# One of four sums per step moves from VectorE to GpSimd in a 30-step row-wise recurrence

## The chip, the cores and the metric

The kernel runs on all 8 cores of one Trainium2 chip. Each core works on 8 of the 64 graphs, with no exchange between cores. The metric is the device time of the slowest core, in microseconds, as a median of runs. One core has TensorE (PE: matmuls and transposes, writes PSUM), VectorE (DVE), ScalarE (ACT: activation functions), GpSimd (POOL) and SyncE (SP: here it only issues transfers). Each engine runs its own list of instructions in order, and waits on semaphores for the others.

## The reference

The input x is 64 graphs of 128 rows by 128 channels. A short graph layer comes first, then a recurrence of 30 steps on each row:

```
x = x + gnn(layernorm(x), adj)          # masks of 4 relations, two einsums, bias
h = layernorm(x)
30 times:
    h = h + 0.01 * tanh(h)
    h = h * sigmoid(h)                  # silu
    h = layernorm(h) * ln_w + ln_b
    h = h @ W.T + b
x = x + h
```

## The kernel before

A core's 8 graphs are taken as 4 duos (j = 0 to 3) of 2 graphs, so that one elementwise instruction covers 128 partitions by 256 columns in fp32. Two duos make a wave (w = 0, 1), which shares one computation of the reciprocal roots.

H holds 100·h. A step i does the following, and each engine does it for all duos before it goes to the next kind of work:

- ScalarE makes T = tanh(H/100) for duos 0 to 3 (L363).
- The sum U = H + T is made in one of two ways. For duos 0 and 3 (`SUM_BY_PE`) TensorE adds them in PSUM by two products with the identity (L652, L656). For duos 1 and 2 (`SUM_BY_DVE`) VectorE adds them into SBUF (L541).
- ScalarE makes G = silu(U/100) for duos 0 to 3 (L368).
- VectorE takes the statistics of G (L398, four times), and from them the reciprocal root of each graph in three small instructions a wave (L416, L423, L427).
- TensorE transposes G (L661), ScalarE copies the transposed G to SBUF (`g_t`, L372), and TensorE multiplies it by the folded weight (L667, graphs in the order 0, 3, 5, 1, 2, 4, 7, 6). An fp32 product shows as two matmul records.
- The result is scaled by the root and gets the bias row: for six graphs VectorE does both (L557, graphs 0, 1, 2, 4, 7, 6). For graphs 3 and 5 (`BY_ACT`) ScalarE scales (V, L380) and GpSimd adds the bias (L309). Graph 3 is the second of duo 1, graph 5 the second of duo 2. The next step's tanh of duo 2 so waits for GpSimd's sum on graph 5.

The lists of all engines are written out by hand in this order. The semaphores of the part around the change are `tanh_ready[j]` (raised by L363), `sum_ready[j]` (raised by whoever makes the sum, awaited by the silu L368) and `silu_ready[j]` (awaited by the statistics and the transposes). GpSimd's list in a step holds only the two sums of L309.

Of the kernel before, what the change touches and what calls it, by code (L numbers as in the profile page):

```python
# [28 lines left out]
ALU = mybir.AluOpType  # L29
# [67 lines left out]
BY_ACT = (3, 5)  # L97
PRODUCTS = (0, 3, 5, 1, 2, 4, 7, 6)

SUM_BY_DVE = (1, 2)  # L100
SUM_BY_PE = (0, 3)

N_WEIGHT_DMAS = 2
# [3 lines left out]
def build(nc, x, adj_t, gw, vectors, fw, out):  # L107
    ctx = ExitStack()
    with ctx:
        def sb(name, shape, dt=FP32):  # L110
            return ctx.enter_context(nc.sbuf_tensor(name, shape, dt))
# [4 lines left out]
        def sems(name, n):  # L116
            return [sem(f"{name}{i}") for i in range(n)]
# [31 lines left out]
        H = sb("H", [P, DUOS, DUO, P])  # L149
        V = sb("V", [P, DUOS, DUO, P])  # L150
        T = sb("T", [P, DUOS, DUO, P])
        U = sb("U", [P, DUOS, DUO, P])
# [11 lines left out]
        def blocks(t):  # L164

            return t.rearrange("p (g k) -> p g k", k=BLOCK)
# [62 lines left out]
        tanh_ready = sems("tanh_ready", DUOS)  # L229
        sum_ready = sems("sum_ready", DUOS)  # L230
# [15 lines left out]
        @block.sync  # L246
        def _(sp):
            load(sp, x_in, x, (0, 1), x_loaded[0])
            load(sp, x_in, x, (1, 2), x_loaded[1])
            load(sp, x_in, x, (2, 4), x_loaded[2])  # L250
            sp.dma_start(gw_sb[:], gw).then_inc(gw_loaded, 16)
            sp.dma_start(rows[:], vectors.rearrange("(a k) c -> a k c", a=1).to_broadcast([P, 4, P])).then_inc(
                weights_loaded, 16)
            sp.dma_start(fw_sb[:], fw).then_inc(weights_loaded, 16)
            for w in range(WAVES):
                for j in range(w * PER_WAVE, (w + 1) * PER_WAVE):
                    sp.wait_ge(o_ready[j], 1)
                for g in BY_ACT:
                    if g // WAVE == w:
                        sp.wait_ge(biased[g], STEPS)  # L260
                sp.dma_start(out[:, w * WAVE:(w + 1) * WAVE, :].rearrange("p (j g) c -> p j g c", g=DUO),
                             o_sb[:, w * PER_WAVE:(w + 1) * PER_WAVE]).then_inc(stored, 16)
            sp.wait_ge(stored, 16 * WAVES)


        @block.gpsimd
        def _(pool):
            nc.gpsimd.memset(ident[:], 0.0).then_inc(zeroed, 1)
            nc.gpsimd.memset(factors[:], 0.0).then_inc(zeroed, 1)
            nc.gpsimd.memset(coefs[:], 0.0).then_inc(zeroed, 1)  # L270
            pool.wait_ge(zeroed, 3)
            nc.gpsimd.affine_select(out=ident[:], in_=ident[:], compare_op=ALU.not_equal, fill=1.0, base=0,
                                    pattern=[[-1, P]], channel_multiplier=1).then_inc(ident_ready, 1)

            for w in range(WAVES):
                nc.gpsimd.memset(blocks(factors[:, w])[:, :, ONE_AT], 1.0)
            for i, factor in enumerate(ROOT_FACTORS):
                for k, c in enumerate(IN_POWERS):
                    last = nc.gpsimd.memset(blocks(coefs[:, i])[:, :, 3 * k], c * factor * math.sqrt(P))
            last.then_inc(scan_ready, 1)  # L280

            pool.wait_ge(adj_loaded[2], 16)
            nc.gpsimd.tensor_copy(adj_b[:, PER_WAVE:], adj_in[:, PER_WAVE:]).then_inc(adj_cast[2], 1)

            def with_bias(j):
                nc.gpsimd.tensor_tensor(xg[:, j], x_in[:, j], gb_row.unsqueeze(1).to_broadcast([P, DUO, P]),
                                        ALU.add).then_inc(xg_ready[j], 1)

            pool.wait_ge(weights_loaded, 16 * N_WEIGHT_DMAS)
            for loaded in x_loaded:  # L290
                pool.wait_ge(loaded, 16)
            for j in range(PER_WAVE):
                with_bias(j)
            nc.gpsimd.tensor_tensor(fw_w[:], fw_sb[:], lnw_row, ALU.mult).then_inc(fw_scaled, 1)
            nc.gpsimd.tensor_tensor(fw_b[:], fw_sb[:], lnb_row, ALU.mult).then_inc(fw_scaled, 1)
            for j in range(PER_WAVE, DUOS):
                with_bias(j)

            pool.wait_ge(b_raw_ready, 1)
            for j in range(DUOS):  # L300
                pool.wait_ge(x1_ready[j], 1)
                nc.gpsimd.tensor_tensor(x1b[:, j], x1[:, j], b_raw[:].unsqueeze(1).to_broadcast([P, DUO, P]),
                                        ALU.add).then_inc(x1b_ready[j], 1)

            def add_bias(i, g):
                j, e = divmod(g, DUO)
                final = i == STEPS - 1
                pool.wait_ge(scaled[g], i + 1)
                nc.gpsimd.tensor_tensor((o_sb if final else H)[:, j, e], V[:, j, e],  # L309
                                        x1b[:, j, e] if final else b_row[:], ALU.add).then_inc(biased[g], 1)  # L310

            pool.wait_ge(b_row_ready, 1)
            for i in range(STEPS):
                for g in BY_ACT:
                    add_bias(i, g)

# [74 lines left out]
        def _(dve):  # L391
# [147 lines left out]
            def add_tanh(i, j):  # L539
                dve.wait_ge(tanh_ready[j], i + 1)  # L540
                tt(U[:, j], H[:, j], T[:, j], ALU.add).then_inc(sum_ready[j], 1)  # L541
# [22 lines left out]
            for i in range(STEPS):  # L564
                n = FIRST_STEP + i
                for j in SUM_BY_DVE:
                    add_tanh(i, j)
# [144 lines left out]
```

## Time and profile before

| | value |
|---|---|
| median of 3 runs | 170.99 us (170.4 to 171.27) |
| the profiled execution | 170.89 us |
| its span on the slowest core (core 2) | 169.0 us |
| spans of the 8 cores | 167.2 to 169.0 us |
| granted TensorE clock in the stretch of the 30 steps | 1.00 of full |
| DVE busy in the span | 153.6 us (91%) |
| ACT busy in the span | 140.1 us (83%) |
| POOL busy in the span | 36.7 us (22%) |

The span runs from the first to the last instruction of a core. Busy shares count how long an engine had an instruction under way; two instructions of one engine overlap in the trace by a part of their length, since the next one starts while the last one drains. So the distance from start to start says what an instruction costs its engine, and its end says when others can go on. All times below are in microseconds from the span's start on core 2 unless another core is named.

### The profile page before, as it was taken

How to read it: one execution, taken by the hardware profiler on the slowest of the kernel's cores; microseconds unless marked ns; L12 is line 12 of the kernel's file. 1: busy time of each engine (PE TensorE's matmuls, PEld its weight loads, DVE VectorE, ACT ScalarE, POOL GpSimd, SP SyncE). 2: the span in 40 equal slices, each digit the busy share in tenths (PEclk: the TensorE clock that was granted, in tenths of full speed). 3: DMA queues.
4: the chain of work that ended last, by engine and by line, in shares of the span. 5: the costliest groups of instructions: out<-in, count | busy, mean ns of one | idle time of the engine just before them, and what ended most of it. 6: DMA issues, size and time to landing. Idle time of an engine off the chain costs nothing.

```text
span 169.0 us, 3780 instructions; the slowest of 8 cores (167.2 to 169.0 us)
## 1 busy us (share of the span) xinstructions
PE 162.7 (96%) x1106; PEld 142.5 (84%) x1106; DVE 153.6 (91%) x601; ACT 140.1 (83%) x441; POOL 36.7 (22%) x101
## 2 busy tenths in 40 slices
PE   7599999999999999999999999999999999999992
PEld 7489898878888888888888888888888888988882
DVE  1299979999999999999999999999999999999993
ACT  4148518999999999999999999999999999999991
POOL 4073061112222221112222222111122222221112
PEclk9969999999999999999999999999999999999998
DMA  3900000000000000000000000000000000000003
GB/s 102 273 14 0 6 0 0 2 6 0 0 2 4 0 0 0 2 6 0 0 0 4 2 2 0 4 0 0 0 6 0 2 0 0 4 2 0 0 4 124
DMA packets 1604, 2.40 MB, mean 14 GB/s; under 512 B 176, under 2 KB 816, under 8 KB 1584
## 3 DMA queue, kind: packets, MB, share of 16 engines
q1 hardware_dynamic: 1152, 1.64, 3.0%
q10 hardware_dynamic: 432, 0.52, 1.2%
q8 instruction: 9, 0.15, 0.4%
q14 instruction: 11, 0.09, 0.2%
HBM read 1.64 MB, written 0.52 MB: 13 GB/s over the span
## 4 chain that ended last, share of the span: by engine, by line
DVE 44%; ACT 29%; issue 11%; PE 9%; DMA 4%; ACTq 1%; DVEq 0%
DVE st L398 26%; ACT T L363 19%; DVE root L427 9%; ACT V L380 5%; ACT G L368 5%; PE ps L605 4%; DVE factors L416 4%; DMA adj_in<-in_adj 4%; DVE factors L423 3%; PE ps L611 3%; PE ps L593 2%; DVE H L557 2%; DVE H L506 1%; DVE o_sb L557 1%; ACTq L379 0%
## 5 line engine op out<-in xcount | busy, mean ns | idle before, releaser
L667 PE MATMUL ps<-w_eff,g_t 128*128 128x128 f32 x480 | 64.4, 287 | 0.0
L667 PEld LDWEIGHTS ps<-w_eff,g_t 128*128 128x128 f32 x480 | 59.0, 190 | 1.9
L557 DVE SCALAR_TENSOR_TENSOR H<-ps,root,b_row 128x128 f32<-128x128 f32 x174 | 50.3, 345 | 0.8
L309 POOL TENSOR_TENSOR H<-V,b_row 128x128 f32<-128x128 f32 x58 | 26.4, 455 | 111.1 <-ACT V L380 111.0
L398 DVE BATCH_NORM_STATS2 st<-G 128x6 f32<-128x256 f32 x120 | 45.2, 424 | 4.2 <-ACT G L368 0.2
L363 ACT ACTIVATE T<-H 128x256 f32<-128x256 f32 x120 | 43.2, 407 | 4.1 <-DVE H L506 3.5
L656 PE MATMUL ps<-T,ident 128*128 128x256 f32 x120 | 37.6, 395 | 0.0
L652 PE MATMUL ps<-H,ident 128*128 128x256 f32 x120 | 35.9, 381 | 0.1
L372 ACT COPY g_t<-ps 128x256 f32<-128x256 f32 x120 | 35.9, 396 | 0.0
L661 PE MATMUL ps<-ident,G 128*128 128x128 f32 x240 | 32.2, 277 | 0.0
L661 PEld LDWEIGHTS ps<-ident,G 128*128 128x128 f32 x240 | 27.6, 140 | 4.7
L380 ACT ACTIVATE V<-ps,root 128x128 f32<-128x128 f32 x60 | 22.0, 367 | 10.3 <-DVE root L427 8.8
L656 PEld LDWEIGHTS ps<-T,ident 128*128 128x128 f32 x120 | 20.2, 189 | 7.6 <-ACT T L363 6.2
L541 DVE TENSOR_TENSOR U<-H,T 128x256 f32<-128x256 f32 x60 | 22.6, 417 | 0.1
L368 ACT ACTIVATE G<-ps 128x256 f32<-128x256 f32 x60 | 22.4, 374 | 0.0
L652 PEld LDWEIGHTS ps<-H,ident 128*128 128x128 f32 x120 | 18.5, 190 | 4.0 <-DVE H L506 0.5
L368 ACT ACTIVATE G<-U 128x256 f32<-128x256 f32 x60 | 21.3, 404 | 0.0
L427 DVE TENSOR_TENSOR_SCAN root<-factors,coefs 128x64 f32<-128x64 f32 x64 | 18.3, 286 | 0.0
L611 PE MATMUL ps<-zeros 128*128 128x128 f32 x64 | 11.0, 348 | 3.1 <-DMA adj_in<-in_adj 2.1
L611 PEld LDWEIGHTS ps<-zeros 128*128 128x128 f32 x64 | 10.6, 260 | 3.4 <-DMA adj_in<-in_adj 2.3
L416 DVE TENSOR_SCALAR factors<-st 128x16 f32<-128x16 f32 x64 | 11.3, 177 | 0.2
L423 DVE TENSOR_SCALAR factors<-factors 128x40 int32<-128x40 int32 x64 | 11.1, 173 | 0.0
(46 smaller groups left out, 61.2 us busy)
## 6 DMA issues: line engine op xcount, KB each, us to landing
out<-o_sb SPq DMA_DIRECT2D x2, 256.0 KB, 2.1
adj_in<-in_adj ACTq DMA_DIRECT2D x2, 128.0 KB, 4.7
x_in<-in_x SPq DMA_DIRECT2D x2, 128.0 KB, 4.5
x_in<-in_x SPq DMA_DIRECT2D x1, 256.0 KB, 6.7
adj_in<-in_adj ACTq DMA_DIRECT2D x1, 256.0 KB, 6.9
gw_sb<-in_L_gnn_weight SPq DMA_DIRECT2D x1, 256.0 KB, 7.1
rows<-in_vectors SPq DMA_DIRECT2D x1, 256.0 KB, 6.0
fw_sb<-in_L_ffn_W SPq DMA_DIRECT2D x1, 64.0 KB, 7.0
```

The lines of the kernel that those rows point to most:

```text
L363: nc.scalar.activation(T[:, j], H[:, j], ACT.Tanh, scale=1.0 / HSCALE).then_inc(tanh_ready[j], 1)
L368: nc.scalar.activation(G[:, j], source, ACT.Silu, scale=1.0 / HSCALE).then_inc(silu_ready[j], 1)
L372: nc.scalar.copy(g_t[:, j], gt_ps[j]).then_inc(gt_ready[j], 1)
L380: nc.scalar.activation(V[:, j, e], result_ps(g), ACT.Copy, scale=root_of(g)).then_inc(scaled[g], 1)
L398: nc.vector.bn_stats(st[:, j], src[:, j].rearrange("p g c -> p c g")).then_inc(stats_ready[j // PER_WAVE], 1)
L427: nc.vector.tensor_tensor_scan(root[:, w], factors[:, w], coefs[:, factor_of(n)], 0.0, ALU.mult, ALU.add).then_inc(root_op[w], 1)
L557: done = stt(out=(o_sb if final else H)[:, j, e], in0=result_ps(g), scalar=root_of(g), in1=x1b[:, j, e] if final else b_row[:], op0=ALU.mu ...
L611: nc.tensor.matmul(warm_ps, zeros[:], zeros[:], start=True, stop=True)
L652: nc.tensor.matmul(u_ps[j], ident[:], H[:, j], start=True, stop=False)
L656: nc.tensor.matmul(u_ps[j], ident[:], T[:, j], start=False, stop=True).then_inc(sum_ready[j], 1)
L661: last = nc.tensor.transpose(gt_ps[j][:, e], G[:, j, e], ident[:])
L667: nc.tensor.matmul(result_ps(g), g_t[:, j, e], w_eff[:], start=True, stop=True).then_inc(product_ready[g], 1)
```

## The change

The sum of duo 2 goes from VectorE's list to GpSimd's. It stands there ahead of the step's two bias sums, and waits for the tanh of duo 2. Nothing else is changed; the same semaphore is raised by the other engine.

```diff
-SUM_BY_DVE = (1, 2)
+SUM_BY_DVE = (1,)
+SUM_BY_POOL = (2,)
 SUM_BY_PE = (0, 3)
@@ in the list of GpSimd
+            def add_tanh(i, j):
+                pool.wait_ge(tanh_ready[j], i + 1)
+                nc.gpsimd.tensor_tensor(U[:, j], H[:, j], T[:, j], ALU.add).then_inc(sum_ready[j], 1)
+
             pool.wait_ge(b_row_ready, 1)
             for i in range(STEPS):
+                for j in SUM_BY_POOL:
+                    add_tanh(i, j)
                 for g in BY_ACT:
                     add_bias(i, g)
```

VectorE, from the last result of a step to the third statistics of the next, before:

```order
L557 SCALAR_TENSOR_TENSOR H<-ps,root,b_row 128x128 [waits root_op1,product_ready6]
L541 TENSOR_TENSOR U<-H,T 128x256 [waits tanh_ready1]
L541 TENSOR_TENSOR U<-H,T 128x256 [waits tanh_ready2]
L398 BN_STATS st<-G 128x6 [waits silu_ready0]
L398 BN_STATS st<-G 128x6 [waits silu_ready1]
L398 BN_STATS st<-G 128x6 [waits silu_ready2]
```

The same place after; the line numbers are 7 higher, since the file has 7 more lines:

```order
L564 SCALAR_TENSOR_TENSOR H<-ps,root,b_row 128x128 [waits root_op1,product_ready6]
L548 TENSOR_TENSOR U<-H,T 128x256 [waits tanh_ready1]
L405 BN_STATS st<-G 128x6 [waits silu_ready0]
L405 BN_STATS st<-G 128x6 [waits silu_ready1]
L405 BN_STATS st<-G 128x6 [waits silu_ready2]
```

One sum, the one that waits for the tanh of duo 2, is gone between the sum of duo 1 and the first statistics.

GpSimd, two steps in the middle of the recurrence, after (before, only the four rows `H<-V,b_row` stand there):

```order
L315 TENSOR_TENSOR U<-H,T 128x256 [waits tanh_ready2]
L310 TENSOR_TENSOR H<-V,b_row 128x128 [waits scaled3]
L310 TENSOR_TENSOR H<-V,b_row 128x128 [waits scaled5]
L315 TENSOR_TENSOR U<-H,T 128x256 [waits tanh_ready2]
L310 TENSOR_TENSOR H<-V,b_row 128x128 [waits scaled3]
L310 TENSOR_TENSOR H<-V,b_row 128x128 [waits scaled5]
```

The new sum stands behind the bias sum of graph 5 of the step before, and ahead of that of graph 3 of its own step.

## Rows read from the trace of the kernel before

**Rows 1.** The page: busy us (share of the span) x instructions, by engine.
```profile
PE 162.7 (96%) x1106; PEld 142.5 (84%) x1106; DVE 153.6 (91%) x601; ACT 140.1 (83%) x441; POOL 36.7 (22%) x101
```

**Rows 2.** Chain of waits over one step; start us, us, what.
```profile
94.99 0.29 ACT V L380
95.28 0.28 issue
...
95.99 0.72 ACT T L363 x2
96.71 0.28 ACT G L368
...
97.01 1.10 DVE st L398 x3
...
99.68 0.29 ACT V L380
```

**Rows 3.** Timeline of ScalarE in that step; start us, us, engine, line, operation, xcount.
```profile
94.99 0.37 ACT L380 ACTIVATE V<-ps,root 128x128 f32<-128x128 f32 x1 [0.28 <-DVE root L427]
...
95.99 0.42 ACT L363 ACTIVATE T<-H 128x256 f32<-128x256 f32 x1
96.31 0.40 ACT L363 ACTIVATE T<-H 128x256 f32<-128x256 f32 x1
96.62 0.36 ACT L368 ACTIVATE G<-ps 128x256 f32<-128x256 f32 x1
...
97.19 0.40 ACT L368 ACTIVATE G<-U 128x256 f32<-128x256 f32 x1
97.50 0.38 ACT L368 ACTIVATE G<-ps 128x256 f32<-128x256 f32 x1
...
98.29 0.41 ACT L372 COPY g_t<-ps 128x256 f32<-128x256 f32 x1
```

**Rows 4.** Timeline of GpSimd in that step, graph 5's bias sum.
```profile
95.44 0.46 POOL L309 TENSOR_TENSOR H<-V,b_row 128x128 f32<-128x128 f32 x1 [0.20 <-ACT V L380]
```

**Rows 5.** Timeline of VectorE in that step.
```profile
96.12 0.41 DVE L541 TENSOR_TENSOR U<-H,T 128x256 f32<-128x256 f32 x1
96.45 0.42 DVE L541 TENSOR_TENSOR U<-H,T 128x256 f32<-128x256 f32 x1
...
97.69 0.42 DVE L398 BATCH_NORM_STATS2 st<-G 128x6 f32<-128x256 f32 x1
```

**Rows 6.** GpSimd's 128x256 sums: duration ns min/median/max, first and last start.
```profile
L302 POOL TENSOR_TENSOR x1b<-x,b_raw x4: 722/726/733, 21.2 to 23.2; 128x256 f32<-128x256 f32 x4
L286 POOL TENSOR_TENSOR xg<-x_in,rows x4: 722/746/846, 10.1 to 13.4; 128x256 f32<-128x256 f32 x4
```

**Rows 7.** Timeline, first step: ScalarE's tanh of duo 3 behind VectorE's first H.
```profile
25.35 0.34 DVE L506 TENSOR_SCALAR H<-x,st,root 128x128 f32<-128x128 f32 x1
...
25.72 0.42 ACT L363 ACTIVATE T<-H 128x256 f32<-128x256 f32 x1
```

**Rows 8.** Timeline of TensorE around that step.
```profile
94.39 0.39 PE L667 MATMUL ps<-w_eff,g_t 128*128 128x128 f32 x2
...
96.16 0.38 PE L656 MATMUL ps<-T,ident 128*128 128x256 f32 x1
...
97.08 0.38 PE L656 MATMUL ps<-T,ident 128*128 128x256 f32 x1
...
98.53 0.60 PE L667 MATMUL ps<-w_eff,g_t 128*128 128x128 f32 x3
```

**Rows 9.** Timeline of VectorE: the result of graph 1 in that step.
```profile
94.82 0.35 DVE L557 SCALAR_TENSOR_TENSOR H<-ps,root,b_row 128x128 f32<-128x128 f32 x1
```

**Rows 10.** Timeline before the steps: GpSimd beside VectorE's masks, core 2.
```profile
13.39 0.28 DVE L466 TENSOR_SCALAR mask<-adj_b 128x512 f16<-128x512 f16 x1
...
13.40 0.85 POOL L286 TENSOR_TENSOR xg<-x_in,rows 128x256 f32<-128x256 f32 x1
```

**Rows 11.** The same place on core 0.
```profile
11.76 0.27 DVE L466 TENSOR_SCALAR mask<-adj_b 128x512 f16<-128x512 f16 x1
...
11.73 0.88 POOL L286 TENSOR_TENSOR xg<-x_in,rows 128x256 f32<-128x256 f32 x1 [0.72 <-DMA fw_sb<-in_L_ffn_W]
```

**Rows 12.** Timeline of VectorE beside GpSimd's first xg, core 2 (10.11 to 10.88).
```profile
10.22 0.75 DVE L453 TENSOR_SCALAR part<-x_in,st,root 128x128 f16<-128x128 f32 x1
10.89 0.96 DVE L460 TENSOR_TENSOR part<-xn,part 128x256 f16<-128x256 f32 x1
```

## Prediction

> **What bounds the kernel now.** I read three views, in this order. First the busy line [rows 1]: TensorE, VectorE and ScalarE are all over 80% busy and GpSimd is at 22%. That says the change takes work from a full engine to an idle one, but not whether the full engine is late anywhere. Second the chain of waits over one step [rows 2]: it is a loop. From one ScalarE scaling V of graph 5 (94.99) to the next (99.68) it is 4.69 us, and 30 such steps are 141 of the span's 169 us. In the loop, ScalarE scales graph 5, there are 0.28 us that the chain calls issue, then tanh of duos 2 and 3, silu of duo 0, the statistics and roots on VectorE, and V again. The sum of duo 2 isn't in it. Third the timelines of that step [rows 3 to 5], which say what the 0.28 us are: V of graph 5 ends at 94.99 + 0.37 = 95.36, GpSimd's bias sum runs from 95.44 to 95.90, and the tanh of duo 2 starts at 95.99. So GpSimd is already on the loop with that sum, 0.08 us behind ScalarE and 0.09 us ahead of it.
>
> Every term below is a slack read from these timelines. They have two decimals, so each slack is good to about 0.01 us, and 0.01 us a step is 0.3 us in the end.
>
> **What the change takes away.** VectorE loses its second sum, which starts 0.33 us after the first (96.12, 96.45) and ends at 96.87 [rows 5]. What is late next? The first statistics, at 97.01, needs the silu of duo 0, which ends at 96.62 + 0.36 = 96.98 [rows 2, 3]. VectorE has already been idle for 0.14 us then; with the sum gone it is idle from 96.53 and waits for the same silu. That silu stands behind four tanh in ScalarE's list, at 96.62, right behind the tanh of duo 3 at 96.31, with the same 0.31 us that the next pair of 128x256 instructions has (97.19, 97.50) [rows 3]. Nothing of that waits for VectorE's sums. The gain from the removed 0.33 us is 0.
>
> **What it adds.** 30 sums of 128x256 on GpSimd. The trace has no H + T on GpSimd, but it has eight fp32 sums of the same size and two SBUF inputs: 0.72 to 0.73 us beside little VectorE work, up to 0.85 us, and 0.88 us on another core, beside VectorE's masks [rows 6, 10, 11]. I take 0.73. GpSimd is free: its last bias sum ended at 95.90 and the next one is not due until 99.5, so nothing queued behind the new sum is late. The question is only when the silu of duo 2 can start:
>
> - tanh of duo 2 ends: 95.99 + 0.42 = 96.41 (96.40 with rounding) [rows 3]
> - GpSimd starts 0.08 behind a ScalarE end [rows 3, 4]: 96.48
> - the sum: 0.73, so it ends at 97.21
> - ScalarE starts behind another engine's end by 0.03 (25.69 to 25.72) [rows 7]: 97.24
>
> The silu of duo 2 starts at 97.19 today, because ScalarE gets to it then and not because of its sum, ready since 96.87. The new sum is late by 0.05 us. With the bounds of the sum's duration, 0.72 to 0.88, the silu is 0.04 to 0.20 late. Also, ScalarE would wait in a place where it ran through; behind its other wait in the step, the tanh of duo 2, the next start came 0.32 instead of 0.31 us later and the instruction took 0.42 instead of 0.40 [rows 3], so some 0.01 to 0.02 may come on top.
>
> **What the 0.05 us costs.** Two ways lead from this silu back into the loop.
>
> - By VectorE: the third statistics starts at 97.69, since it is third in line. Its silu ends at 97.19 + 0.40 = 97.59, plus 0.03 is 97.62. There is 0.07 us of slack, more than 0.05. Cost 0. If the silu were late by more, the excess comes in each step.
> - By ScalarE and TensorE: the silu of duo 3 (97.50) and the four copies move with it. They were paced by the sum of duo 3 on TensorE, which ends at 97.46 and is 0.04 behind [rows 3, 8], so they move by about 0.05, perhaps 0.07 with the restart. The products follow the copies (copy of duo 2 ends at 98.70, its product starts at 98.80 [rows 3, 8]) and then run back to back through the next step's sum of duo 0. That sum's last matmul starts at 96.16, ends at 96.54, and ScalarE could take it at 96.58 where it gets there at 96.62. Slack 0.04. So the silu of duo 0 is 0.01 to 0.03 late. But this way goes round only every second step: late silu 2 of step i delays silu 0 of step i+1, that delays the tanh of duo 2 of step i+2. Half of it counts: 0.005 to 0.015 us a step.
>
> A side branch: the result of graph 1 on VectorE (94.82) starts 0.04 behind the end of its product (94.39 + 0.39 = 94.78) [rows 8, 9], so all of VectorE's results move by 0.05. The last of them frees the tanh of duo 3; it starts at 96.31, the sum of duo 1 starts right behind that last result, at 96.12, one start-to-start distance of about 0.26 after it, so that result starts at 95.86, ends at 96.20 and could be taken at 96.23. Slack 0.08. Cost 0.
>
> Sum: 29 steps (in the first the sum is needed no earlier than in the others, but nothing has piled up) by 0.005 to 0.015 is 0.15 to 0.45 us; I take 0.2. The profiled execution was 170.89 us, 0.10 under the median, so against the median I forecast 170.99 + 0.2 = 171.2 us: no change that can be told. What a measurement of this kernel tells from no change is about 0.5%, 0.85 us or 0.03 us a step.
>
> **Rivals.**
>
> *The two engines shut each other out (slower).* GpSimd's sum starts at 96.48 while VectorE's sum of duo 1 still runs to 96.53. Before the steps such overlaps cost something: a conversion on VectorE takes 0.75 beside GpSimd's xg, VectorE's sum after it 0.96, where its sums of 128x256 in the steps take 0.42 [rows 12, 5]; and GpSimd's xg takes 0.85 and 0.88 beside the masks [rows 10, 11]. Where VectorE was first, GpSimd's end came at VectorE's end plus 0.58: 13.67 to 14.25, and 12.03 to 12.61. An undisturbed sum is 0.73, so the first 0.15 us of it don't need what VectorE holds. For the new sum: 96.53 + 0.58 = 97.11, ahead of the 97.21 by which it ends anyway. So I expect no cost, with 0.10 to spare. Were the whole sum to start only behind VectorE's, with a lag of 0.08, it would end at 96.61 + 0.73 = 97.34, the silu would start at 97.37, 0.18 late; less the 0.07 of slack that is 0.11 us a step, 3.2 us, 174.2. A delay of 0.10 instead of 0.05 is where it begins to be measurable: 0.03 by VectorE, 0.03 by TensorE. Chance 0.28 for anything from there up; most of it at 0.03 to 0.06 us a step, 172 to 173 us.
>
> The Trainium skill says of this (SBUF — State Buffer, Who interferes with whom) that a VectorE instruction with two SBUF inputs contends with a GpSimd instruction that reads SBUF, and that whichever starts first has the shared pair for its whole length. The rows on the masks agree that the later one is held until the first ends; taken from a start at 96.48 without the 0.15 us, that rule would give an end at 96.53 + 0.73 = 97.26 and a silu 0.10 late, or 0.03 us a step.
>
> *VectorE was the bound after all (faster).* At 91% busy it could be. For it speaks the share; against it, that it waits for the silu of duo 0 in every step, 0.14 us, with the removed sum right ahead of that wait. If a start of that silu followed VectorE's pace, for instance since the tanh of duo 3 waits for its last result, the change still wouldn't help, for that result stands ahead of the removed sum. The price could be no more than 0.03 us a step from smaller effects such as fewer simultaneous accesses: 170.1. Chance 0.07.
>
> *The whole of the longer duration is paid.* 0.73 against 0.42 us is 0.31 a step, 9.3 us, 180.3. It needs the sum to be on the loop in every step; ScalarE does 0.57 us of other work between (silu of duos 0 and 1), so at most 0.2 can be late. Under 0.01, left out.
>
> **How the numbers follow.** My forecast, 0.65: within 0.5%, likeliest 171.2, its own range 170.5 to 171.8. Slower by over 0.5%: 0.28, from the first rival. Faster by over 0.5%: 0.07, from the second. The range of 8 in 10 reaches down to the lower end of the measurement of no change, 170.5, and up into the first rival, to 172.7, which is 0.06 us a step.
>
> **What would show it.** In the profile of the changed kernel: GpSimd's U<-H,T with a median of about 0.73 us, starting 0.08 behind the tanh of duo 2; the silu of duo 2 starting 0.83 to 0.85 us behind the end of that tanh instead of 0.78, with a short idle time of ScalarE ahead of it; VectorE idle for nearly 0.5 us ahead of the first statistics; the period of a step 4.69 to 4.70. GpSimd's sum at 0.80 or more, or VectorE's statistics of duo 2 waiting for the silu in most steps, would make the forecast wrong on the slow side. A silu of duo 0 starting less than 0.31 us behind the tanh of duo 3, or a period under 4.67, would mean that a way through VectorE was missed.

## The result, and the profile after

Over 20 runs of each kernel the median is 171.59 us for the changed kernel and 170.67 us for the one before; the ratio is 1.0049, 95% interval 1.003 to 1.0067. The ratio leaves out two of the changed kernel's runs (184.26 and 173.85 us) that fell in a second, slower state of the chip; by it the change costs 0.84 us. That is on the edge of what the prediction called no change that can be told, but the interval lies above 1: the kernel is slower. The forecast was 171.2 us, in the range of 170.5 to 172.7.

The page of the changed kernel; compare [rows 1]. Columns of the lower lines: line, engine, operation, out<-in, count, busy us and mean ns, idle time ahead and who ended it. The last line is that of the statistics in the kernel before.

```profile
span 170.3 us, 3780 instructions; the slowest of 8 cores (167.7 to 170.3 us)
PE 163.6 (96%) x1106; PEld 141.5 (83%) x1106; DVE 144.5 (85%) x571; ACT 141.3 (83%) x441; POOL 58.5 (34%) x131
...
L405 DVE BATCH_NORM_STATS2 st<-G 128x6 f32<-128x256 f32 x120 | 45.3, 423 | 13.9 <-ACT G L375 13.9
...
L315 POOL TENSOR_TENSOR U<-H,T 128x256 f32<-128x256 f32 x30 | 22.0, 733 | 18.8 <-ACT T L370 18.8
...
L398 DVE BATCH_NORM_STATS2 st<-G 128x6 f32<-128x256 f32 x120 | 45.2, 424 | 4.2 <-ACT G L368 0.2
```

VectorE lost 9.1 us of busy time, and its idle time ahead of the statistics went from 4.2 to 13.9 us, ended by ScalarE's silu. That is 0.46 us a step, where it was 0.14: the removed sum left idleness behind. GpSimd gained 21.8 us.

One step of the timeline, on core 0 of the changed kernel (start us, us); compare [rows 3 to 5]:

```profile
95.44 0.37 ACT L387 ACTIVATE V<-ps,root 128x128 f32<-128x128 f32 x1 [0.28 <-DVE root L434]
...
96.43 0.42 ACT L370 ACTIVATE T<-H 128x256 f32<-128x256 f32 x1
...
96.93 0.72 POOL L315 TENSOR_TENSOR U<-H,T 128x256 f32<-128x256 f32 x1 [0.59 <-ACT T L370]
...
97.69 0.42 ACT L375 ACTIVATE G<-U 128x256 f32<-128x256 f32 x1
...
100.13 0.37 ACT L387 ACTIVATE V<-ps,root 128x128 f32<-128x128 f32 x1 [0.27 <-DVE root L434]
```

The tanh of duo 2 ends at 96.85, GpSimd starts at 96.93, ends at 97.65, and the silu starts at 97.69: 0.84 us behind the end of the tanh, where it was 0.78. Over the steps the silu of duo 2 starts 1.253 us behind the start of the tanh of duo 2, before 1.200 (medians of the trace). So the silu is 0.05 us late, as worked out, and GpSimd's sum has the median of 0.726 us.

What is a step worth? Measured from one V of graph 5 to the next, the median step is 4.696 us, 0.009 to 0.013 more than before on every core. Over 29 steps that is 0.3 us. But the 29 steps together take 137.10 us against 136.17 (medians of the eight cores), 0.93 us more. The rest is in two single steps, on all eight cores alike: one of 4.81 us (the sixth) and one of 5.20 us (the 22nd). Before, no step but the second differs from the median by 0.03 us; that one takes 4.99 us, and it stays long after the change (5.00 to 5.01). Here is the long one on core 2, first ScalarE, then VectorE:

```profile
122.01 0.37 ACT L387 ACTIVATE V<-ps,root 128x128 f32<-128x128 f32 x1 [0.28 <-DVE root L434]
...
126.07 0.37 ACT L387 ACTIVATE V<-ps,root 128x128 f32<-128x128 f32 x1
127.21 0.37 ACT L387 ACTIVATE V<-ps,root 128x128 f32<-128x128 f32 x1 [0.77 <-DVE root L434]
...
125.67 0.29 DVE L434 TENSOR_TENSOR_SCAN root<-factors,coefs 128x64 f32<-128x64 f32 x1
125.88 0.16 DVE L430 TENSOR_SCALAR factors<-factors 128x40 int32<-128x40 int32 x1
126.42 0.35 DVE L564 SCALAR_TENSOR_TENSOR H<-ps,root,b_row 128x128 f32<-128x128 f32 x1 [0.38 <-issue]
126.69 0.42 DVE L434 TENSOR_TENSOR_SCAN root<-factors,coefs 128x64 f32<-128x64 f32 x1
```

The word issue is what matters here: VectorE's result of graph 0 starts 0.35 us late, with its data ready (the root ended at 125.96, and ScalarE used the same root for V at 126.07) and nothing that it waits for. The scan behind it makes the next root, which V of graph 5 needs. It is pushed beside GpSimd's bias sum (126.51 to 126.96) and takes 0.42 instead of 0.28 us. The 0.35 and these 0.14 us are the 0.50 us of the long step.

### The profile page after: what moved, and what is told of

Same layout as the page of the kernel before. It is cut to its first block, busy times and chain, and to the rows that moved or that the text cites. A ratio compares the mean times of both kernels' runs of the same rounds, so it can differ in the third digit from the quotient of the medians.

```text
span 170.3 us, 3780 instructions; the slowest of 8 cores (167.7 to 170.3 us)
## 1 busy us (share of the span) xinstructions
PE 163.6 (96%) x1106; PEld 141.5 (83%) x1106; DVE 144.5 (85%) x571; ACT 141.3 (83%) x441; POOL 58.5 (34%) x131
## 4 chain that ended last, share of the span: by engine, by line
DVE 44%; ACT 30%; issue 11%; PE 9%; DMA 4%; ACTq 1%; DVEq 0%
DVE st L405 25%; ACT T L370 19%; DVE root L434 9%; ACT G L375 5%; ACT V L387 5%; PE ps L612 4%; DVE factors L423 4%; DMA adj_in<-in_adj 4%; DVE factors L430 3%; PE ps L618 3%; PE ps L600 2%; DVE H L564 2%; DVE H L513 1%; DVE o_sb L564 1%; ACTq L386 0%
## 5 line engine op out<-in xcount | busy, mean ns | idle before, releaser
L405 DVE BATCH_NORM_STATS2 st<-G 128x6 f32<-128x256 f32 x120 | 45.3, 423 | 13.9 <-ACT G L375 13.9
L663 PE MATMUL ps<-T,ident 128*128 128x256 f32 x120 | 36.9, 389 | 0.0
L668 PE MATMUL ps<-ident,G 128*128 128x128 f32 x240 | 33.6, 283 | 0.0
L668 PEld LDWEIGHTS ps<-ident,G 128*128 128x128 f32 x240 | 27.0, 141 | 6.6
L315 POOL TENSOR_TENSOR U<-H,T 128x256 f32<-128x256 f32 x30 | 22.0, 733 | 18.8 <-ACT T L370 18.8
L375 ACT ACTIVATE G<-U 128x256 f32<-128x256 f32 x60 | 23.1, 413 | 0.0
L434 DVE TENSOR_TENSOR_SCAN root<-factors,coefs 128x64 f32<-128x64 f32 x64 | 18.8, 294 | 0.0
L548 DVE TENSOR_TENSOR U<-H,T 128x256 f32<-128x256 f32 x30 | 12.4, 415 | 0.1
```

Source lines behind the costliest of these rows:

```text
L375: nc.scalar.activation(G[:, j], source, ACT.Silu, scale=1.0 / HSCALE).then_inc(silu_ready[j], 1)
L405: nc.vector.bn_stats(st[:, j], src[:, j].rearrange("p g c -> p c g")).then_inc(stats_ready[j // PER_WAVE], 1)
L434: nc.vector.tensor_tensor_scan(root[:, w], factors[:, w], coefs[:, factor_of(n)], 0.0, ALU.mult, ALU.add).then_inc(root_op[w], 1)
L663: nc.tensor.matmul(u_ps[j], ident[:], T[:, j], start=False, stop=True).then_inc(sum_ready[j], 1)
L668: last = nc.tensor.transpose(gt_ps[j][:, e], G[:, j, e], ident[:])
```

## The experiments

The theory after the result: VectorE's program comes in pieces, and at the end of a piece VectorE can stand still for some 0.35 us. Removing 30 instructions moved the later ones, and so moved the end of a piece onto an instruction that the loop waits for. The rival was that the two engines shut each other out in those steps, or that GpSimd's own longer program did it. A ratio below is always to the kernel before, with its 95% interval.

**VectorE's instructions back at their old numbers.** The changed kernel and a 128x1 memset in each step:

```diff
                 for j in SUM_BY_DVE:
                     add_tanh(i, j)
+                nc.vector.memset(pad[:], 0.0)
```

> The changed kernel, with a 128x1 memset on VectorE in each step at the place of the removed sum, so that every later VectorE instruction stands at the same number in its program as before the change. Theory (most of the 0.8 us of the change is two single steps, 0.50 and 0.11 us longer on every core, since VectorE's program is fetched in pieces and the end of a piece fell on the instruction that the step waits for): both long steps are gone, the period stays at 4.696 us (median) against 4.685 before, and the time is 29 x 0.010 = 0.3 us over before, ratio 1.002. Rival (the long steps come from GpSimd and VectorE shutting each other out, or from GpSimd's own longer program): both remain, ratio 1.005, as measured for the change.

Measured: ratio 0.9996 (0.9975 to 1.0018). The sixth and the 22nd step are no longer long on any core (the second still is, 5.02 us); median step 4.696 to 4.700, the 29 steps 136.53 us. GpSimd's part is as in the changed kernel, so the two long steps are not its doing. What it does cost is 136.53 less 136.17, 0.36 us, and that is below what this comparison can tell from nothing.

**The old kernel at the new numbers.** Two 128x1 memsets on VectorE, ahead of all its work:

```diff
             nc.vector.memset(zeros[:], 0.0).then_inc(zeros_ready, 1)
+            nc.vector.memset(pad[:, 0:1], 0.0)
+            nc.vector.memset(pad[:, 1:2], 0.0)
```

> The kernel before, with two 128x1 memsets on VectorE at its start, where it waits for the first transfer; all its later instructions stand two places further on, so that the scaled result of graph 0 in step 21 stands where it stands in the changed kernel. Theory of the fetched pieces: one step near the 21st is about 0.5 us longer on every core, all others stay at 4.685 us, ratio 1.002 to 1.003 with the sum of duo 2 still on VectorE. Rival (it needs GpSimd's sum): no long step, ratio 1.000.

Measured: ratio 1.0042 (1.0025 to 1.006), from two instructions of 0.06 us in a place where VectorE is idle. The median step is 4.685 to 4.689 as before, but two steps, the fifth and the 21st, are 5.17 to 5.19 us, on every core. I had expected one. The timeline of VectorE on core 7 at the first and at the second of them:

```profile
47.01 0.16 DVE L426 TENSOR_SCALAR factors<-factors 128x40 int32<-128x40 int32 x1
47.56 0.35 DVE L560 SCALAR_TENSOR_TENSOR H<-ps,root,b_row 128x128 f32<-128x128 f32 x1 [0.39 <-issue]
...
122.53 0.16 DVE L426 TENSOR_SCALAR factors<-factors 128x40 int32<-128x40 int32 x1
123.07 0.35 DVE L560 SCALAR_TENSOR_TENSOR H<-ps,root,b_row 128x128 f32<-128x128 f32 x1 [0.38 <-issue]
```

Counted from 0 over all records of VectorE, waits included, the late instructions are numbers 187 and 571; in the changed kernel, 187 (0.13 us late) and 571 (0.35 us late). 571 less 187 is three times 128. The slower time of the changed kernel comes thus mostly from where its VectorE list stands (0.6 of the 0.93 us of the trace), with no part of its arithmetic in it.

**The removal alone.** The kernel before, with no sum of duo 2 on any engine (the silu of duo 2 takes the tanh alone: that sum is left out of the computation), and the 128x1 memset in its place:

```diff
-SUM_BY_DVE = (1, 2)
+SUM_BY_DVE = (1,)
+NO_SUM = (2,)
```

> The kernel before without the sum of duo 2 on any engine (its silu is taken from tanh alone, so this part of the computation is left out), and the 128x1 memset on VectorE in its place. Theory (VectorE's removed sum stands ahead of a wait for the silu of duo 0 and is worth nothing): period 4.685 us, ratio 1.000. Rival (VectorE was the bound): up to 0.33 us less a step, ratio down to 0.94.

Measured: ratio 1.0007 (0.9979 to 1.0034), median step 4.684 to 4.689. The removed sum was worth nothing to the loop, as the prediction said. VectorE at 91% busy was not the bound.

**The addition alone.** VectorE keeps its sum, and GpSimd makes one beside it for nobody:

```diff
+            def sum_too(i, j):
+                pool.wait_ge(tanh_ready[j], i + 1)
+                nc.gpsimd.tensor_tensor(U_too[:], x1[:, j], T[:, j], ALU.add)
...
             for i in range(STEPS):
+                sum_too(i, 2)
```

> The kernel before, where VectorE makes the sum of duo 2, and GpSimd also makes a 128x256 sum of two SBUF tiles at the same time, into a tile that nobody reads. It starts some 0.03 us behind VectorE's second sum. Theory (the later one is held until the first ends, and a 256-column sum of GpSimd ends 0.58 us behind VectorE's end): GpSimd's sum takes about 0.97 us instead of 0.73, VectorE's sums stay at 0.42 us, the period stays at 4.685 us, ratio 1.000. Rival (no such hold): GpSimd's sum takes 0.73 us. Rival (the hold goes both ways): VectorE's sum is longer than 0.5 us and the ratio over 1.01.

Measured: ratio 1.0003 (0.9976 to 1.0031), median step 4.686 to 4.692. The timeline of both engines on core 0:

```profile
97.88 0.98 POOL L315 TENSOR_TENSOR U_too<-x,T 128x256 f32<-128x256 f32 x1 [0.59 <-ACT T L369]
...
97.51 0.75 DVE L547 TENSOR_TENSOR U<-H,T 128x256 f32<-128x256 f32 x2
```

VectorE's second sum ends at 98.26, GpSimd's at 98.86, 0.60 behind it; VectorE's two took 0.75 us as in the kernel before (0.33 + 0.42, [rows 5]). The 0.58 us read from the two places before the steps [rows 10, 11] was good to 0.02.

**The duos changed over.** In the changed kernel GpSimd takes the sum of duo 1, whose silu has time for it, VectorE that of duo 2:

```diff
-SUM_BY_DVE = (1,)
-SUM_BY_POOL = (2,)
+SUM_BY_DVE = (2,)
+SUM_BY_POOL = (1,)
```

and the 128x1 memset in front of VectorE's sum.

> The duos change places: GpSimd makes the sum of duo 1 and VectorE that of duo 2, with a 128x1 memset on VectorE so that its instructions keep their numbers. The tanh of duo 1 ends just before that of duo 2 starts, GpSimd comes free 0.09 us before that, so its sum runs from 0.06 to 0.79 us behind the start of the tanh of duo 2, and the silu of duo 1 is due at 0.89: it is in time. But VectorE's sum of duo 2, due at 0.47, falls inside GpSimd's. Theory (the later one is held): VectorE's sum ends at 1.15 to 1.2 instead of 0.88, the first statistics, due at 1.03, starts 0.1 to 0.15 us late, and the period is 4.80 us, ratio 1.02. Rival (no hold on VectorE where its sum is the later one): period 4.685 us, ratio 1.000, and this would be the better way to give GpSimd a sum.

Measured: ratio 1.0036 (1.0011 to 1.006), but the median step is 4.681 to 4.685: no loss in the steps, and my 4.80 was wrong. The timelines of core 4, GpSimd and VectorE, in the middle and in the first step:

```profile
94.50 0.73 POOL L316 TENSOR_TENSOR U<-H,T 128x256 f32<-128x256 f32 x1 [0.15 <-ACT T L371]
94.89 0.62 DVE L549 TENSOR_TENSOR U<-H,T 128x256 f32<-128x256 f32 x1 [0.22 <-ACT T L371]
...
22.10 0.73 POOL L316 TENSOR_TENSOR U<-H,T 128x256 f32<-128x256 f32 x1
22.22 0.76 DVE L435 TENSOR_TENSOR_SCAN root<-factors,coefs 128x64 f32<-128x64 f32 x1
```

VectorE is held: its sum takes 0.62 instead of 0.42 us and ends 0.28 behind GpSimd's 95.23. My expectation laid 0.33 to 0.4 us on it, as if the whole sum had still to be done, and the first statistics (due 0.58 us behind the start of the sum) gets by with what is left. In the first step it isn't so mild: the scan that gives the root takes 0.76 instead of 0.29 us, on the path, and from the first tanh to the first V of graph 5 it is 8.81 us instead of 8.35. That 0.46 us, once, agrees with the measured 0.6 (0.2 to 1.0).

**A later sum.** The changed kernel with the memset on VectorE, and 128 columns of memset on GpSimd between its wait and its sum:

```diff
                 pool.wait_ge(tanh_ready[j], i + 1)
+                nc.gpsimd.memset(late[:], 0.0)
                 nc.gpsimd.tensor_tensor(U[:, j], H[:, j], T[:, j], ALU.add).then_inc(sum_ready[j], 1)
```

> The changed kernel with the memset on VectorE as before, and a 128x128 memset on GpSimd between its wait and its sum, which makes the sum some 0.15 to 0.2 us later. Theory of the two ways: with the silu of duo 2 late by d (0.05 in the changed kernel), VectorE's third statistics takes d + 0.01 - 0.07 in each step; for d = 0.2 to 0.25 that is 0.14 to 0.19 us, a period of 4.83 to 4.88 us, ratio 1.025 to 1.035. Rival (the whole lateness is paid): 4.89 to 4.94 us. Rival (only half is ever paid): 4.77 to 4.80 us.

Measured: ratio 1.0245 (1.0185 to 1.0305), median step 4.833 to 4.844, the silu of duo 2 late by 0.199 us against the kernel before. The step costs 0.15 of these 0.20 us; the theory's d + 0.01 - 0.07 gives 0.14, and VectorE's third statistics is indeed 0.14 us later (1.847 behind the start of the tanh of duo 2, before 1.710; medians of core 2 and core 4). Neither all of it is paid nor half.

**A shorter sum.** The changed kernel with the memset on VectorE, and GpSimd adds 224 of the 256 columns (the other 32 of U are set to zero once at the start, which leaves their sum out):

```diff
+SUMMED = 224
...
-                nc.gpsimd.tensor_tensor(U[:, j], H[:, j], T[:, j], ALU.add).then_inc(sum_ready[j], 1)
+                u, h, t = (a[:, j].rearrange("p g c -> p (g c)")[:, 0:SUMMED] for a in (U, H, T))
+                nc.gpsimd.tensor_tensor(u, h, t, ALU.add).then_inc(sum_ready[j], 1)
```

> The changed kernel with the memset on VectorE, where GpSimd adds 224 of the 256 columns of duo 2 (the other 32 stay zero, so their silu is that of zero). Its sum takes 0.66 instead of 0.73 us, and the silu of duo 2 is no longer late. Theory: the 0.01 us a step of the changed kernel are its lateness of 0.05 us and nothing else: period 4.685 us, ratio 1.000. Rival (they come from GpSimd's accesses beside the others): 4.696 us stay.

Measured: ratio 1.000 (0.9961 to 1.004), median step 4.685 to 4.687, the sum 0.662 us. The silu of duo 2 starts 1.200 us behind the tanh's start as before the change. So the 0.011 us a step belong to the 0.05 us of lateness and not to GpSimd's presence. Three points of one curve: 0 us late costs 0, 0.05 costs 0.01, 0.20 costs 0.15.

**Duos 2 and 3 trade turns.** An attempt at a gain from the idle VectorE, on the changed kernel with the memset: `PRODUCTS = (0, 3, 1, 5, 2, 7, 6, 4)`, tanh, silu, transposes, copies and statistics in the order 0, 1, 3, 2, results 0, 1, 2, 7, 6, 4.

> The changed kernel with the memset on VectorE, and duos 2 and 3 trade turns in every list: tanh, silu and copies in the order 0, 1, 3, 2, transposes and statistics too, products 0, 3, 1, 5, 2, 7, 6, 4, results 0, 1, 2, 7, 6, 4. The tanh that waits for GpSimd's bias sum is then the last of the four, which leaves 0.3 us for it, and the tanh of duo 3 takes its place 0.01 us earlier than the tanh of duo 2 had; GpSimd's sum is behind the last tanh, and its silu the last of four. Theory: the silu of duo 0 comes 0.03 us earlier, the last silu is 0.03 us late, which half counts or is hidden; period 4.66 us, ratio 0.995. Rival (the late last silu pushes the copies and products): 4.70 us or more, ratio 1.003.

Measured: ratio 1.0527 (1.0469 to 1.0585), median step 4.973. Then the same order with both sums on VectorE, without the memset:

> The order of turns 0, 1, 3, 2 of the run before, with both sums on VectorE as in the kernel before. That run had a period of 4.97 us and a chain that was TensorE's alone. Theory (TensorE's own list is at fault: it waits for the last silu, and then has transposes, products and sums back to back until the next): here the last silu comes some 0.1 us earlier than with GpSimd's sum of 0.73 us, so the period is 4.85 to 4.90 us, ratio 1.03 to 1.045. Rival (the late sum of GpSimd alone was at fault): 4.70 us or less, ratio 1.00.

Measured: ratio 1.0477 (1.0456 to 1.0498), and the median step 4.971 to 4.978, the same again. So GpSimd's sum has no part in the longer step. I had expected an earlier last silu and a step of 4.85 to 4.90 us; but the last silu isn't earlier, it starts 2.84 us behind V of graph 5 in both runs, since it stands in line behind the silu of duo 3. The timelines of ScalarE and TensorE with GpSimd's sum, core 1:

```profile
96.41 0.41 ACT L377 ACTIVATE G<-U 128x256 f32<-128x256 f32 x1
...
96.99 0.38 ACT L377 ACTIVATE G<-ps 128x256 f32<-128x256 f32 x1 [0.17 <-PE ps L666]
97.27 0.41 ACT L377 ACTIVATE G<-U 128x256 f32<-128x256 f32 x1
97.58 0.36 ACT L381 COPY g_t<-ps 128x256 f32<-128x256 f32 x1
...
96.36 0.59 PE L666 MATMUL ps<-T,ident 128*128 128x256 f32 x2
...
98.01 1.74 PE L677 MATMUL ps<-w_eff,g_t 128*128 128x128 f32 x12
```

The silu of duo 3, now third, waits for TensorE's sum of duo 3, which ends at 96.95. Behind it come one more silu and the copies, then the products, and TensorE does products and sums back to back until the next sum of duo 3. I read this as a loop of TensorE and ScalarE, closed by my order; in the old order the silu of duo 3 is the last, and its sum is just in time.

**ScalarE has such a piece too.** In the kernel before, the second step is 4.99 us on all cores; V of graph 5, number 59 of ScalarE's records, is 0.31 us late. On core 2, V of graph 5 of the first and of the second step:

```profile
29.10 0.37 ACT L380 ACTIVATE V<-ps,root 128x128 f32<-128x128 f32 x1 [0.28 <-DVE root L427]
...
34.09 0.37 ACT L380 ACTIVATE V<-ps,root 128x128 f32<-128x128 f32 x1 [0.59 <-DVE root L427]
```

One more 128x1 activation at ScalarE's start:

```diff
             nc.scalar.activation(warm[:], ident[:, 0:1], ACT.Silu)
+            nc.scalar.activation(warm_too[:], ident[:, 0:1], ACT.Silu)
```

> The kernel before with one 128x1 activation more on ScalarE at its start, where it waits for the transfers. In the kernel before the second step is 4.99 us long instead of 4.69 on every core: ScalarE's V of graph 5 starts 0.31 us late there, with its wait already over. Theory (the end of a fetched piece of ScalarE's program falls on it): one place further on, the piece ends on the wait ahead of it, where ScalarE is idle for 0.28 us and more anyway, and the second step is 4.69 to 4.75 us; ratio 0.9985. Rival (it is something of the second step itself): 4.99 us stays, ratio 1.000.

Measured: ratio 0.9984 (0.9971 to 0.9996). The second step is now 4.68 to 4.69 us, and instead the 24th is 4.96. Its timeline on core 4, ScalarE:

```profile
130.55 0.71 ACT L365 ACTIVATE T<-H 128x256 f32<-128x256 f32 x2
131.56 0.72 ACT L365 ACTIVATE T<-H 128x256 f32<-128x256 f32 x2 [0.30 <-issue]
```

The late tanh of duo 2 is number 443; 443 less 59 is again three times 128. The sum over the 29 steps is the same as before, 136.14 us, so the stall was moved and not removed. The measured 0.9984 is then more than the trace explains; I take it for the edge of what the comparison can tell. The mean span of the eight cores, over all runs, is 0.11 us shorter, give or take 0.15 (two standard errors): no change either.

**Five places.** The same with five activations, chosen so that none of the numbers 59, 187, 315 and 443 is an instruction right behind a wait of its own:

```diff
+            for k in range(5):
+                nc.scalar.activation(warm_too[:, k:k + 1], ident[:, 0:1], ACT.Silu)
```

> The kernel before with five 128x1 activations more on ScalarE at its start. The long steps of the runs so far all have an instruction at number 59 + 128 k of its engine's records standing right behind a wait of its own (59 and 443 of ScalarE, 187 and 571 of VectorE). Five places further on, the numbers 59, 187, 315 and 443 of ScalarE fall on a copy, two waits and the tanh of duo 0, none of them right behind a wait. Theory: no long step at all, the second step and all others 4.69 us, the stretch of 29 steps 135.9 us against 136.2, ratio 0.998, faster than both kernels. Rival (some step is long wherever the list stands): one step of about 5.0 us stays, ratio 1.000.

Measured: ratio 0.9961 (0.9943 to 0.9979), median 170.18 us beside 170.77 for the kernel before: faster than both kernels. No long step on any core, the second one 4.68 to 4.69 us, the 29 steps 135.88 us against 136.17. Here is the second step on core 4, without a gap ahead of the tanh and with the usual 0.28 us ahead of V:

```profile
28.28 0.37 ACT L383 ACTIVATE V<-ps,root 128x128 f32<-128x128 f32 x1 [0.28 <-DVE root L430]
...
32.97 0.37 ACT L383 ACTIVATE V<-ps,root 128x128 f32<-128x128 f32 x1 [0.28 <-DVE root L430]
33.24 1.45 ACT L366 ACTIVATE T<-H 128x256 f32<-128x256 f32 x4
```

The 0.3 us of the trace are half of the measured 0.6 (interval 0.36 to 0.97 us), which goes by the slowest core of each run. The mean span of the eight cores, over the runs that the ratio uses, is 167.44 us against 167.79: 0.35 us shorter, give or take 0.24 (two standard errors). That agrees with the trace, and the other half needs no cause of its own.

## Why the prediction came out as it did

*What the change takes away: 0.* Right, and shown by the removal alone.

*The lateness of the silu: 0.05 us.* Right: it starts 1.253 instead of 1.200 us behind the start of the tanh. Its terms were 0.08, 0.73 and 0.03; measured 0.08, 0.726 and 0.03.

*The way through VectorE: 0.07 us of slack, then paid in full.* Right at both doses: nothing seen at 0.05, and 0.14 paid of 0.20, with 0.01 by the other way.

*The way through TensorE: 0.005 to 0.015 us a step.* The median step says 0.009 to 0.013. In the trace of core 4 the first product starts 2.43 us ahead of the next tanh of duo 2 instead of 2.46, TensorE's sum of duo 0 is later by 0.03, and the silu of duo 0 ends 0.01 later, 1.002 instead of 0.993 us behind the start of the tanh. It does so with a longer time of its own (0.372 instead of 0.364), not with a later start. That half of the excess is paid each step, because this way takes two steps to come round, agrees with these numbers; no run tests the half by itself.

*Sum: 0.2 us.* Here the prediction missed. The sum had only a term that is the same in every step. 29 steps of 0.010 are 0.3 us, and 0.6 us came from two single steps. The step of the working that failed is the one that puts the removed instructions at 0 and leaves it there: it holds for their work, but removal also renumbers all later instructions of that engine, by 30 at the end, and the sum has no term for that. The second step of the kernel before, 4.99 us among steps of 4.69, was in the trace and would have raised the question; I read one step from the middle and took it for all. That the time still lay in the range and within 0.5% is luck: the width was left for another cause, 0.84 us lies just inside the 0.85 us of no change that can be told, and the forecast was added to 170.99 us, the median of three runs, where 20 runs of the same kernel gave 170.67. So 171.2 looks nearer to 171.59 than 0.2 is to 0.84.

*The rival of engines that shut each other out.* The hold is real in both directions, and where the later one ends was given by the rows before the steps: GpSimd 0.60 behind VectorE (forecast 0.58), VectorE's sum 0.28 behind GpSimd. (In [rows 11] VectorE was not the first by the recorded starts, 11.76 against 11.73; the 0.58 holds there all the same.) In the changed kernel GpSimd's sum is held twice, in the first and the sixth step, where it took 0.84 and 0.80 to 0.83 us; the others are at 0.72 to 0.73, as VectorE's sum of duo 1 ended soon enough. The spare was about 0.04 us and not the 0.10 worked out: VectorE's sum of duo 1 ends 0.58 us behind the start of the tanh of duo 2 instead of 0.55, by the prediction's own side branch, and with 0.60 on top that is 1.18, where GpSimd ends at 1.22. The Trainium skill's rule (SBUF — State Buffer, Who interferes with whom), that the one that starts first keeps the shared pair for its whole length and the other is blocked, agrees with the runs in kind; counted from the recorded start it gave 0.73 us behind VectorE's end, and the measured 0.60 decides. The sixth step, 0.11 us longer, is not lost by this hold, though GpSimd's sum is held in it. A result of VectorE was 0.13 us late (number 187), and so the last result, and so the tanh of duo 3, by 0.10 us on every core, and all that follows. That is the prediction's side branch: of its slack of 0.08 us the shift of 0.05 had left 0.03, and 0.13 is 0.10 more than that. With the old numbers the long step is gone, though the other hold, in the first step, stays.

*The rival that VectorE was the bound.* Refuted by the removal alone.

## What to carry to other kernels

In a loop whose engines are each within some hundredths of a microsecond of each other, read every round of it in the trace, not one from the middle: a stall that comes in two rounds of thirty costs more here than a change of work in all thirty. When an edit adds or removes instructions of an engine, run it once more with dummy instructions that restore the old numbering, before the difference is put down to the work. And take an engine's busy share for what it is: VectorE at 91% gave up a third of a microsecond a step for nothing, since the next thing it does waits for another engine.

## What the runs showed of the hardware

An instruction that waits for more than one semaphore has a wait record of its own ahead of it in the trace. At number 59 + 128 k of an engine's records (59, 443 on ScalarE; 187, 571 on VectorE) an instruction right behind such a record started 0.34 to 0.42 us behind it, where 0.06 to 0.07 is usual with the engine idle, on all eight cores. It was 0.28 to 0.36 us late by that where the engine had little or nothing else under way. Where the engine was busy, the delay is hidden: number 315 in the run with one more activation, the tanh of duo 1, also starts 0.34 us behind its wait, but the tanh ahead of it runs meanwhile, and it is 0.04 us late. A result right behind a result was 0.13 us late. The delay moves with the number, not with the work: shown by four kernels. In the other kernels, numbers 315 and 699 fell on waits or on instructions with no wait record ahead of them, and nothing that the loop waits for was late there.

The traces also tie these numbers to the fetching of the program. Two queues carry instructions, with the same packets in every kernel (packets, MB, share of the DMA engines):

```profile
q8 instruction: 9, 0.15, 0.4%
q14 instruction: 11, 0.09, 0.2%
```

Those of the second queue are 8192 bytes each. For each of the late instructions, in the kernel before, the changed one and the two shifted ones, on every core, one of them starts 0.65 to 0.97 us behind the start of that instruction (medians 0.66 to 0.69). The same happens at these numbers where nothing is late, as at ScalarE's 443 in the kernel before. So the numbers are the places where the engine fetches its next piece of program. Since the transfer starts behind the late instruction, that instruction doesn't wait for it; what the engine does in the 0.35 us stays open. The Trainium skill (Runtime: NRT & Kernel Launch, Instruction fetch mechanics) says that an engine refills its instruction memory in 16 KiB blocks of 256 instructions and that the cost of crossing a block is mostly hidden. Here packets of 16384 bytes are on the first queue alone, and for ScalarE and VectorE the measurement decides: the numbers are 128 apart, with 8192 bytes. And where the loop waits for a late instruction, up to 0.5 us of it isn't hidden.

GpSimd's 128x256 fp32 sum takes 0.73 us and VectorE's 0.42, and either is held while the other reads two SBUF tiles: 0.98 and 0.62 us. VectorE's scan, a small instruction with two SBUF inputs, took 0.76 instead of 0.29 us behind such a sum, and 0.42 instead of 0.28 behind the bias sum in the long step; both times it ended 0.15 us behind GpSimd.
